# Transposed attention outputs copied whole before they are split into high and low halves

## The edit

ScalarE copies bkF whole to a new tile `o_raw` in f32 and signals `ot_raw`; then it copies `o_raw` to oT_hi. VectorE makes oT_lo from `o_raw`. The scores, and the last `ffn1` group of step 3, wait for `ot_raw` in place of `ot_lo`. To make room, the statistics of the last norm move into a part of the work tile.

```diff
--- before.py
+++ after.py
@@ -108,6 +108,7 @@
         h2T = [sb(f"h2T_{k}", [P, T], F32R) for k in ("hi", "lo")]
         gT = [sb(f"gT_{k}", [P, NF, T], F32R) for k in ("hi", "lo")]
         oT = [sb(f"oT_{k}", [P, T], F32R) for k in ("hi", "lo")]
+        o_raw = sb("o_raw", [P, T])
         state = sb("state", [P, CH - 1, DV1])
         routed = sb("routed", [P, CH, 2, ROW])
 
@@ -168,6 +169,8 @@
 
         x3_all = take(B * T, ring_end)
         xc = x3_all.rearrange("p (b c d) -> p b c d", b=B, c=CH)
+        u_stats = take(len(UNITS) * CH * 6).rearrange("p (u c s) -> p u c s", u=len(UNITS), c=CH)
+        u_mv = take(len(UNITS) * CH * 2).rearrange("p (u c s) -> p u c s", u=len(UNITS), c=CH)
         assert spot[0] <= WORK * T
         z = [v_aug[:, n * 2 * T:(n + 1) * 2 * T] for n in range(4)]
         z += [gT[n // 2][:, 2 * (n % 2):2 * (n % 2) + 2, :].rearrange("p f t -> p (f t)").bitcast(F32) for n in range(4)]
@@ -216,8 +219,6 @@
         padi = sb("padi", [P, E], U32)
         pcol = sb("pcol", [P, 1])
         padf = sb("padf", [P, 2 * E, 2])
-        u_stats = sb("u_stats", [P, len(UNITS), CH, 6])
-        u_mv = sb("u_mv", [P, len(UNITS), CH, 2])
         u_ve = sb("u_ve", [P, len(UNITS), CH])
         u_rs = sb("u_rs", [P, len(UNITS), CH])
         u_nmr = sb("u_nmr", [P, len(UNITS), CH])
@@ -247,8 +248,8 @@
         q_mm, k_mm, v_mm, sc_mm, kt_mm, u_mm, o_mm, ot_mm, wo_mm = (
             sem(n) for n in ("q_mm", "k_mm", "v_mm", "sc_mm", "kt_mm", "u_mm", "o_mm", "ot_mm", "wo_mm"))
 
-        q_relu, q_exp, k_relu, k_exp, v_sb, kt_sb, ot_hi, yT_sb = (
-            sem(n) for n in ("q_relu", "q_exp", "k_relu", "k_exp", "v_sb", "kt_sb", "ot_hi", "yT_sb"))
+        q_relu, q_exp, k_relu, k_exp, v_sb, kt_sb, ot_raw, ot_hi, yT_sb = (
+            sem(n) for n in ("q_relu", "q_exp", "k_relu", "k_exp", "v_sb", "kt_sb", "ot_raw", "ot_hi", "yT_sb"))
 
         q_phi, k_phi, a_msk, s_part, s_sb, o_den, o_sb, ot_lo = (
             sem(n) for n in ("q_phi", "k_phi", "a_msk", "s_part", "s_sb", "o_den", "o_sb", "ot_lo"))
@@ -607,7 +608,7 @@
                 if g == 0:
                     pe.wait_ge(k_phi, 1)
                 if g > 1:
-                    pe.wait_ge(ot_lo, g - 1)
+                    pe.wait_ge(ot_raw, g - 1)
                 if p == 4 and not first:
                     pe.wait_ge(gelu_sb, b * NF)
                 scores(g)
@@ -670,7 +671,7 @@
                         ffn1(b - 1, 1, bkB)
                         pe.wait_ge(v_sb, CH + g + 1)
                         ffn1(b - 1, 2, bkE)
-                        pe.wait_ge(ot_lo, g)
+                        pe.wait_ge(ot_raw, g)
                         ffn1(b - 1, 3, bkF)
                     if p == 4:
                         a_free(g)
@@ -887,7 +888,9 @@
 
             def ot_high(g):
                 act.wait_ge(ot_mm, g + 1)
-                copy(oT[0][:, :], bkF[:, :]).then_inc(ot_hi, 1)
+                copy(o_raw[:, :], bkF[:, :]).then_inc(ot_raw, 1)
+                act.wait_ge(ot_raw, g + 1)
+                copy(oT[0][:, :], o_raw[:, :]).then_inc(ot_hi, 1)
 
             def ktok_copy(g):
                 act.wait_ge(kt_mm, g + 1)
@@ -1282,7 +1285,7 @@
 
             def ot_low(g):
                 dve.wait_ge(ot_hi, g + 1)
-                low(oT[1][:, :], bkF[:, :], oT[0][:, :]).then_inc(ot_lo, 1)
+                low(oT[1][:, :], o_raw[:, :], oT[0][:, :]).then_inc(ot_lo, 1)
 
             def mask(g):
                 dve.wait_ge(sc_mm, g + 1)
```

## What the kernel has to compute

```python
Q = _phi((x @ Wq).reshape(b, t, H, DH)).transpose(0, 2, 1, 3)
K = _phi((x @ Wk).reshape(b, t, H, DH)).transpose(0, 2, 1, 3)
V = (x @ Wv).reshape(b, t, H, DV).transpose(0, 2, 1, 3)
S = jnp.cumsum(jnp.einsum('bhti,bhtj->bhtij', K, V), axis=2)
z = jnp.cumsum(K, axis=2)
num = jnp.einsum('bhti,bhtij->bhtj', Q, S)
den = jnp.maximum(jnp.einsum('bhti,bhti->bht', Q, z), EPS_DEN)[..., None]
out = (num / den).transpose(0, 2, 1, 3).reshape(b, t, H * DV)
return out @ Wo
```

## Baseline

| what | value |
|---|---|
| median of the runs | 689.6 us (688.66 to 690.31) |
| the profiled execution's own time | 688.95 us |
| its span in the profile | 686.9 us |
| granted TensorE clock, mean | 0.999 |
| TensorE matmuls busy | 649.0 us, 94% |
| VectorE busy | 530.4 us, 77% |
| ScalarE busy | 425.6 us, 62% |
| GpSimd busy | 246.2 us, 36% |

### One profiled run, no edit

One profiled execution on the slowest core, in us unless ns is written; L12 is line 12 of the kernel. 1 busy time (PEld: TensorE's weight loads), 2 busy tenths in 40 slices (PEclk: granted clock), 3 DMA queues, 4 the chain that ended last, 5 costly groups with the idle time before them and its releaser, 6 DMA issues.

```text
span 686.9 us, 23205 instructions
## 1 busy us (share of the span) xinstructions
PE 649.0 (94%) x9314; PEld 556.0 (81%) x9314; DVE 530.4 (77%) x1567; ACT 425.6 (62%) x846; POOL 246.2 (36%) x273
## 2 busy tenths in 40 slices
PE   2899999999999999999999999999988999999995
PEld 1678888887888788788878887887778989999983
DVE  3877787887878788878878786889788778566674
ACT  3666576558566845765585668456645666666646
POOL 5300013125313412331253134123316557765664
PEclk9999999999999999999999999999999999999999
DMA  8250010001000100100010000001031233354536
GB/s 250 77 101 17 3 33 17 18 19 49 24 16 13 52 27 15 52 18 17 19 49 25 14 19 28 17 15 37 2 89 50 71 91 124 107 155 126 167 134 185
DMA packets 47289, 40.28 MB, mean 59 GB/s; under 512 B 9872, under 2 KB 42000, under 8 KB 47184
## 3 DMA queue, kind: packets, MB, share of 16 engines
q1 hardware_dynamic: 35984, 25.19, 13.3%
q0 software_dynamic: 4784, 10.39, 4.5%
q10 hardware_dynamic: 6416, 3.22, 1.6%
HBM read 23.12 MB, written 15.66 MB: 56 GB/s over the span
## 4 chain that ended last, share of the span: by engine, by line
PE 63%; DVE 19%; ACT 10%; issue 3%; POOL 3%; DMA 1%; ACTq 0%; DVEq 0%; POOLq 0%
PE banks_o L735 9%; PE banks_sc L570 5%; PE banks_o L550 4%; DVE work L1273 3%; PE banks_o L562 3%; PE bank_u L583 3%; PE bank_u L543 3%; DVE work L1289 3%; PE bank_q L442 3%; PE bank_q L444 3%; PE bank_q L443 2%; ACT work L912 2%; ACT work L910 2%; PE banks_sc L442 2%; PE bank_k L442 2%
## 5 line engine op out<-in xcount | busy, mean ns | idle before, releaser
L1744 POOL DMA_INDIRECT routed_rows<-routed,slot x64 | 63.2, 988 | 145.2 <-PE banks_sc L570 98.2
L841 ACT ACTIVATE work<-bank_u 128x384 f32<-128x384 f32 x64 | 31.4, 491 | 98.9 <-PE bank_u L583 98.7
L1289 DVE TENSOR_TENSOR work<-banks_sc,causal 128x1024 f32<-128x1024 f32 x64 | 77.7, 1215 | 0.2 <-PE banks_sc L570 0.2
L735 PE MATMUL banks_o<-w,work 128*128 x624 | 76.2, 276 | 0.0
L735 PEld LDWEIGHTS banks_o<-w,work 128*128 128x128 f32 x624 | 72.9, 192 | 0.3 <-issue 0.2
L550 PE MATMUL banks_o<-v_aug,work 128*64 128x65 f32 x2048 | 70.7, 222 | 0.0
L1712 POOL TENSOR_SCALAR ve<-mv 128x4 f32<-128x4 f32 x24 | 4.7, 195 | 170.2 <-DVE mv L1155 170.0
L550 PEld LDWEIGHTS banks_o<-v_aug,work 128*64 128x64 f32 x2048 | 65.3, 138 | 0.0
L1273 DVE SCALAR_TENSOR_TENSOR work<-bank_q,work 128x512 f32<-128x512 f32 x64 | 43.7, 683 | 23.5 <-ACT work L906 23.0
L1273 DVE SCALAR_TENSOR_TENSOR work<-bank_k,work 128x512 f32<-128x512 f32 x64 | 44.2, 690 | 21.4 <-ACT work L912 21.4
L570 PE MATMUL banks_sc<-work 64*64 64x128 f32 (+1 forms) x2048 | 56.8, 249 | 1.2 <-ACT v_aug L841 0.7
(11 more groups left out here) (327 smaller groups left out, 1795.7 us busy)
## 6 DMA issues: line engine op xcount, KB each, us to landing
work<-routed_rows SPq DMA_DIRECT2D x20, 132.0 KB, 2.1
xg_more<-routed_rows SPq DMA_DIRECT2D x19, 132.0 KB, 2.1
work<-in_L_attn_x SPq DMA_DIRECT2D x16, 128.0 KB, 2.1
stage<-in_L_ffn_w SPq DMA_DIRECT2D x8, 256.0 KB, 2.6
work<-moe_input ACTq DMA_DIRECT2D x8, 256.0 KB
v_aug<-expert_results SPq DMA_DIRECT2D x4, 512.0 KB, 6.9
work<-in_L_attn_x SPq DMA_DIRECT2D x31, 64.0 KB, 2.9
out<-work SPq DMA_DIRECT2D x6, 256.0 KB, 3.1
```

Source lines behind the costliest of these rows:

```text
L735: mm = pe.matmul(Y[t % 2][:, blk(k)], hTe[t % 2][:, f, blk(k)], w2[:, bass.ds(e[t] * F + f * D, D)], start=(f == 0), stop=(f == NF - 1))
L1289: dve.tensor_tensor(am_all.rearrange("p (x m) s -> p x (m s)", m=2), sc_banks.rearrange("p (x s) -> p x s", s=2 * P), causal[:, :, :].rear ...
L1744: pool.indirect_dma_start(rows_d, bass.IndirectOffsetOnAxis(slot[:, k, c:c + 1], 0), routed[:, c, k, :], None).then_inc(sct, 16)
```

## A guess before measuring

The prediction took TensorE to bound the attention steps, its matmuls busy 94% of the span. Its terms were 689.6 - 5 + 2 + 2 + 3.5 = 692 us; it forecast 692.3 us, 80% range 686 to 697.

## On the chip

Run time went up by 1.2%.

The changed kernel takes 697.5 us (median of 8 runs, 696.4 to 698.4) against 689.1 us before on the same chips: ratio 1.0119, 95% interval [1.0105, 1.0133]. It is 8.3 us slower. The executions of one kernel differ by 2 to 3 us with the granted clock (the changed kernel took 696.4 to 696.9 us at 0.997 or 0.998 and 697.4 to 698.4 us at 0.995 or 0.996), so effects of 1 to 3 us are read from the times of the steps in the traces, and not from the totals.

The account below looks back on a forecast made before the run.

Parts of the forecast that it names:

- The early release of the bank: Attention scores no longer wait for oT_lo: up to 0.25 us per step, kept in 20 of 46 steps, about -5 us.
- Copies elsewhere fall into ScalarE's idle time: ScalarE's added copies outside the priced places fall into its idle time (62% busy), with no cost in the sum.
- The copy in the chain to the Gelus: One more copy in ScalarE's unbroken run puts Gelus and waiting scores about 0.5 us later: 7 x 0.5 = 3.5 us.
- The second norm: VectorE's normalisation behind oT_lo, awaited by TensorE at L454: 0.3 us late in 7 sequences, 2 us lost.
- The third norm: VectorE's third normalisation, three steps after the second: as much lost again, 2 us, as an estimate.

## Review

### Why the direction was right and the size wrong

The prediction said 692.3 us, range 686 to 697, likely slower. Its terms add up to 692.1 us. The kernel took 697.5 us against 689.1 on the same chips: slower by 8.3 us where 2.7 had been forecast, and just above the range. A sequence has eight steps, numbered 0 to 7; times of steps are means over the seven sequences that have work of an earlier one woven in.

**The main cause.** In one step of each sequence TensorE waits longer for VectorE's second norm and for ScalarE's last Gelu. The time from the scores of step 3 to those of step 4 grew from 10.42 to 11.81 us in seven sequences: 9.7 us. It has three parts, each taken out by a run of its own. With the third pair of heads split as before the change (one ScalarE copy in the chain to the Gelus), step 3 shrank by 0.62 us and the kernel to 693.2 us. With the second pair's low half read from the PSUM bank again, and both copies kept, it shrank by 0.38 us. With the first pair done as before, by 0.38 us too. With all three pairs as before it was at 10.41 us and the kernel at 687.1 us.

**The early release of the bank, forecast at 5 us: right.** The scores of a step no longer wait for the subtraction that makes oT_lo. The prediction counted 0.25 us in 20 of 46 steps, as VectorE's chain would hide the rest. Steps 0, 1 and 4 gained 0.14, 0.25 and 0.22 us (4.3 us over seven sequences), and five steps of sequence 0 gained 0.23 to 0.25 each (1.2 us): 5.5 us. Steps 5 and 7 gained nothing; in step 5 the weight loads of the key projection waited 3.0 us in total for VectorE's residual, where it had been 1.4. That it works was shown by making the scores wait for oT_lo again with both copies kept, which brought 706.4 us; part of these 9 us only makes up for the second copy, behind which oT_lo is late (scores began 0.97 us after the matmuls before them had begun, against 0.60 before the change).

**Copies elsewhere fall into ScalarE's idle time: right for five pairs of eight.** With only the first three pairs as before, the five others kept both copies, and the kernel was 0.2% faster than the one before.

**The copy in the chain to the Gelus, forecast at 0.5 us seven times: right in kind, a little small.** ScalarE works without a pause up to the last Gelu, and the scores of step 4 wait for that. The cost was 0.62 us, 4.3 us in all. The second copy reads what the first wrote, and began 0.63 us after it, where an independent one had followed at 0.48 us.

**The second norm, forecast at 0.3 us seven times, 2 us: this is the step that failed.** The prediction had oT_lo begin 0.3 us late and push the norm behind it on VectorE, and with it TensorE's transposition, by as much. It cost 0.76 us seven times, 5.3 us (the 0.38 us of the second pair's operand and the 0.38 us of the first pair): 3.3 of the 5.6 us between the loss forecast and the loss measured. TensorE's transposition behind that norm moved from 1.18 to 1.96 us after the scores of step 3, 0.78 us; its wait grew from 2.1 to 7.6 us in total. The prediction took the oT_lo of step 3 to be late and otherwise unchanged. The lateness there was nearly free: before, the norm already waited 0.32 us for a sum of x1 and xres that GpSimd makes. Two other things moved the norm. First, reading `o_raw` instead of the bank gave the subtraction two SBUF operands just while GpSimd makes that sum. It took 1.6 us instead of 0.68, and ended 0.55 us after that sum; with the bank read again it took 0.68 us under the same sum. The prediction priced the new operand at nothing. Second, the late oT_lo one step earlier delayed VectorE's statistics and through them that very sum, by 0.44 us: with the first pair as before it began 1.38 us ahead of the scores again, and not 0.94. The direction did not hang on this step: with 2 us in place of 5.3 the kernel would still have lost 5.0 us.

The trace of the kernel before could have warned. There VectorE's w_lo, a subtraction of the same size with two SBUF operands, met a subtraction of GpSimd's in the sequences 1 to 7 and took 1.01 to 1.08 us instead of 0.68:

```profile
236.82 1.30 POOL L1734 TENSOR_TENSOR gT_lo<-work,gT_hi 128x512 fp32r<-128x512 f32 x1
...
237.61 1.05 DVE L1145 TENSOR_TENSOR w_lo<-stage,w_hi 128x512 fp32r<-128x512 f32 x1
```

It ended 0.54 us behind GpSimd's instruction.

The Trainium skill, "SBUF — State Buffer", section "SBUF: two separate sides", has this as a rule: VectorE and GpSimd have one port pair in common, which is an exclusive lock, and a VectorE instruction with two SBUF inputs is blocked for the whole of a GpSimd instruction that reads SBUF and started first. For the 128x512 sum the traces agree: in all 28 meetings, seven in each of four kernels, the subtraction ended 0.54 to 0.57 us behind the sum, whether 1.0 to 1.1 us of the sum remained when it began (1.55 to 1.63 us long) or 0.5 to 0.6 us (1.09 to 1.17 us long). For a small GpSimd instruction they do not: with only the first three pairs as before, a subtraction from `o_raw` ran wholly inside GpSimd's 1.04 us on a 128x4 tile in SBUF and took 0.68 us. Why is not shown.

**The third norm, forecast at 2 us as an estimate:** step 6 grew by 0.20 us, 1.4 us over seven sequences, and TensorE waited 1.7 us there. No run took it away, so its cause, the late oT_lo, is argued from the traces only; it was still there with the first three pairs as before.

**Not in the prediction:** step 2 grew by 0.21 us (1.5 us in all), which was undone with the first pair as before, and 0.66 us in step 3 of sequence 0, where the copy of the keys stands behind the second copy (that wait grew from 1.1 to 1.8 us) and which went with the third pair's second copy.

The sum from the steps: 9.7 + 1.5 + 1.4 + 0.7 - 5.5 = 7.8 us, the 494.8 - 487.0 of the attention part; the whole kernel lost 8.3 us.

### What to carry to other kernels

An operand moved from PSUM to SBUF cost nothing in 57 places here, and 0.9 us in the seven where a 128x512 sum ran on GpSimd at that moment; look in the timeline for what runs on GpSimd under the instruction, not at its mean, and in the trace before for a VectorE instruction with two SBUF operands that is longer than its like. Price an added copy by where an engine's chain has no gap before something the bottleneck waits for: here the copy cost nothing net in five steps of eight and 0.62 us in one. And follow a late instruction through one step more than the one where it is late, since its delay came back by way of statistics and another engine's sum.

### What the hardware showed beyond expectation

- The same subtraction of 128x512 takes 0.68 us from the bank, 0.68 to 0.69 us from SBUF alone, 1.16 us when it begins with about 0.6 us of GpSimd's 128x512 addition left to run, and 1.63 us with about 1.1 us left. GpSimd's addition took 1.27 us with or without it. Under two other kinds of GpSimd work, an instruction on a 128x4 tile (0.76 us of it left) and the issue of an indirect DMA (0.69 us left), the subtraction took 0.68 and 0.69 us.
- Two independent ScalarE copies of this size follow each other at 0.48 us though each lasts 0.58 to 0.59 us; a copy that reads what the first wrote begins 0.62 to 0.63 us after it. So the second copy lengthened the chain by 0.68 us in the sequence shown (from 0.48 to 1.16 us). The Trainium skill, "ScalarE: Activation LUTs", section "What ACT_TABLE_LOAD costs", gives the overlap of back-to-back ACTIVATEs as about 93 ns; the trace comes near it (0.59 - 0.48 = 0.11 us).
